# Opening, first batch and tail of an attention and feed-forward kernel rearranged: skewed tail with many buffers, whole-array first projections, v beside v

## The chip, the cores and the metric

The kernel runs on one core of a Trainium2 chip. The metric is the device time in microseconds of one execution, the median of three runs. Five engines work beside one another, each through its own queue in program order: TensorE (PE: matrix products, transposes), VectorE (DVE), ScalarE (ACT), GpSimd (POOL) and SyncE (SP), which issues most transfers (DMA). They meet only through semaphores.

## The reference

Eight sequences of 1024 tokens and 256 columns, 16 heads of 64, all in float32:

```python
def attention(x, q_w, q_b, k_w, k_b, v_w, v_b, l_w, l_b):
    q = einsum('bsd,hpd->bhsp', x, q_w) + q_b      # k and v in the same way
    scores = einsum('bhqp,bhkp->bhqk', q, k) / sqrt(64)
    attn = softmax(scores, axis=2)                 # over the queries, not the keys
    ctx = einsum('bhqk,bhkp->bqhp', attn, v)
    return ctx.reshape(B, S, H * P) @ l_w.T + l_b

def ffn(x, W_r, W_k, W_v, mu_r, mu_k):
    x_prev = shift(x, 1)                           # zeros ahead of token 0
    xr, xk = mu_r * x + (1 - mu_r) * x_prev, mu_k * x + (1 - mu_k) * x_prev
    return sigmoid(xr @ W_r.T) * (square(relu(xk @ W_k.T)) @ W_v.T)

x = x + layernorm(attention(layernorm(x)))
x = x + layernorm(ffn(layernorm(x)))
```

## The kernel before

Heads are taken in pairs, two heads of 64 rows over the 128 partitions. There are 8 batches of 8 pairs, so 64 slots, and in each slot eight blocks of 128 keys. The softmax runs over the queries, which lie in the free dimension: VectorE takes the maximum of a 128x1024 score block of each head, ScalarE the exponential with its sum, and GpSimd scales v by the inverse sum (`scale_v`, buffer v_scaled), before TensorE adds the block to the context (`weighted`). Every product is split: each operand is a high part and a low part in a reduced format (fp32r), and three products high x high, high x low, low x high are summed.

An instruction order written by hand, one per engine, interleaves four pieces of side work into each slot: q and k of the next pair (units 0 to 3), v of one tile of the next batch (`own_v(0)`, `own_v(1)`, evicted by `in_v` into the one buffer v_out and stored to the DRAM scratch v_scr by `store_v`), the transposed x of the next batch, and, later, output projection and feed-forward of a tile of the batch before. `AHEAD` counts let waits start from zero. q/k units and v use 64-row halves of the array, two products side by side (`project_pair`), for which x and w are kept twice, with row halves swapped by transfers (`swap_rows`, `move_w`, `move_xn`).

Slots of batch 0 are called thin (`s.thin`): there is no batch before them, so no projection and no feed-forward. Before slot 0, `first_tiles` loads and normalises eight tiles of batch 0, transposes and splits them, projects v of all eight tiles and q/k of the first pair. At the end of every slot `load_v` fetches the next pair's v once the slot's two v stores have landed.

After the last slot, `last_slot` runs eleven steps in which tile n is projected out, tile n-1 goes through bias, normalisation, residual and y, tile n-2 through mix and feed-forward, tile n-3 through the last normalisation. The buffers att, ff, mix, k_sq and y_t exist once. The last pair's context goes to DRAM and comes back with the others.

Of the kernel before, what the change touches and what calls it, by code (L numbers as in the profile page):

```python
# [5 lines left out]
F32 = mybir.dt.float32  # L6
# [10 lines left out]
def attention_ffn_block(nc, x, wqk, bqk, wv, vb, wl, lb, ffn, mu, out, v_scr, c_scr):  # L17
# [33 lines left out]
    with ExitStack() as ctx:  # L51
# [58 lines left out]
        def sems(names):  # L110
            return [sem(n) for n in names.split()]

        bias_dma, wv_dma, wl_dma, ffn_dma, pool_ready, wv_high, wv_split, weights_high, weights_split = sems(
            "bias_dma wv_dma wl_dma ffn_dma pool_ready wv_high wv_split weights_high weights_split")
# [3 lines left out]
        first_other_dma = sems("first_other_dma0 first_other_dma1")  # L118
# [21 lines left out]
        c_in_dma = sems("c_in_dma0 c_in_dma1")  # L140
        v_out_dma, w_other_dma, xn_other_dma, xt_dma = sems("v_out_dma w_other_dma xn_other_dma xt_dma")
        k_dma = sems("k_dma0 k_dma1")
        c_out_dma, out_dma = sems("c_out_dma out_dma")

# [14 lines left out]
            "sp": ((xt_dma, 32), (v_out_dma, 16), (c_out_dma, 32), (out_dma, 16)),  # L159
# [36 lines left out]
        BIAS_ROW = (1, 2, 0, 1)  # L196
        V_ORDER = (1, 0)
# [18 lines left out]
        class Slot:  # L216


            def __init__(self, i, b, p, par, odd, depth=4, pre=True, xt=True, w=True, qk=True, more=True):
# [6 lines left out]
                self.thin = depth == 0  # L226
# [3 lines left out]
        def walk(fori, first_tiles, slot, last_slot):  # L230
# [21 lines left out]
            last_slot(first, first - 1, first - 2, first - 3, 0, opening=True)  # L252
            with fori(0, 3) as q:
                for par in range(2):
                    last_slot(*(q * 2 + (first + 1 + par - d) for d in range(4)), 1 - par)
            last_slot(first + 7, first + 6, first + 5, first + 4, 1)
            last_slot(None, first + 7, first + 6, first + 5, 0)
            last_slot(None, None, first + 7, first + 6, 1)
            last_slot(None, None, None, first + 7, 0)
# [9 lines left out]
        raw_wv = raw[:, 0:2 * S].rearrange("p (k s c) -> p k s c", k=DC, s=2)  # L269
        raw_wl = raw[:, 2 * S:4 * S].rearrange("p (g d) -> p g d", d=D)  # L270
        raw_x = raw[:, 4 * S:6 * S].rearrange("p (t d) -> p t d", d=D)
        raw_ffn = raw[:, 6 * S:6 * S + 3 * DC * D].rearrange("p (w c) -> p w c", w=3)
# [11 lines left out]
        def first_split(t):  # L284

            return q[:, :, :, :, :] if t < 4 else xt[:, 1]

        def first_bank(t, c):

            return (context, score[1])[t % 2][:, halves(c)]  # L290

        def first_v_out(t):

            return e_ring[:, (4, 5, 0, 1)[t % 4], :]
# [5 lines left out]


# [4 lines left out]
        LAST_OUT, LAST_Y = (score[0][:, 0:D], AT_OUT), score[1][:, 0:D]  # L306

        def context_parts(odd):

            if odd:  # L310
                return [xt[:, B % 2, m, 0, :, :].rearrange("p s (g c) -> p (s g) c", c=P) for m in (HI, LO)]
            return [c_in[:, m, :, :] for m in (HI, LO)]
# [5 lines left out]
        def _(sp):  # L318
# [5 lines left out]
            for r in range(2):  # L324
                for other in range(2):
                    sp.dma_start(raw_wv[head_rows(r), :, other, :],
                                 wv[head_rows(r ^ other), :, halves(r)]).then_inc(wv_dma, 16)
            sp.dma_start(v_bias[:, :], vb.partition_broadcast(P)).then_inc(bias_dma, 16)
            sp.dma_start(qk_bias[:, 0:2, :], bqk).then_inc(bias_dma, 16)
            sp.dma_start(qk_bias[0:Dh, 2, :], bqk[Dh:P, 0, :]).then_inc(bias_dma, 16)  # L330
            sp.dma_start(qk_bias[Dh:P, 2, :], bqk[0:Dh, 0, :]).then_inc(bias_dma, 16)
            sp.dma_start(l_bias[:, :], lb.partition_broadcast(P)).then_inc(bias_dma, 16)
            sp.dma_start(mu_sb[:, :, :], mu).then_inc(bias_dma, 16)
# [45 lines left out]
            def load_context(n, stored, at, odd=0):  # L379
                sp.wait_ge(att_done, at)  # L380
                sp.sem_inc(sp_passed, 1)
                sp.wait_ge(c_out_dma, stored)
                sp.sem_inc(sp_passed, 1)
                for part in (HI, LO):
                    sp.dma_start(context_parts(odd)[part].bitcast(F32), c_scr_tiles[part][n]).then_inc(c_in_dma[odd], 16)
# [9 lines left out]

            def first_tiles():
                load_x(0)
                load_w(0, 0)
                sp.dma_start(raw_wl, wl).then_inc(wl_dma, 16)
                sp.dma_start(raw_ffn, ffn).then_inc(ffn_dma, 16)  # L400
                for g in range(2):
                    sp.wait_ge(first_low, 4 * g + 4)
                    split = first_split(4 * g)
                    swap_rows(split[:, :, :, 1, :], split[:, :, :, 0, :], first_other_dma[g])
                    for other in range(2):
                        sp.dma_start(xt[head_rows(g), 0, :, :, other, :].bitcast(F32),
                                     split[head_rows(g ^ other), :, :, 0, :].bitcast(F32)).then_inc(first_xt_dma, 16)
                    if g == 0:
                        move_w(0)
                load_w(1, 1)  # L410
                for t in range(KT):
# [4 lines left out]
                    if t == 4:  # L416
                        move_k(0, 0, 0)
                    if t == 5:
                        move_k(0, 0, 1)
                for d in first_v_dma:  # L420
                    sp.wait_ge(d, 16 * KT // 4)
                load_v(0, 0)
                move_w(1)
                move_xn(0, 0, 1, 0)

            def slot(s):
                if s.xt:
# [913 lines left out]
```

## Time and profile before

| | |
|---|---|
| median of three runs | 2898.65 us (2897.79 to 2898.69) |
| profiled execution, its own time | 2898.91 us |
| its span | 2896.7 us |
| TensorE busy | 2715.2 us (94%) |
| VectorE busy | 2133.4 us (74%) |
| ScalarE busy | 1724.2 us (60%) |
| GpSimd busy | 925.9 us (32%) |
| moved by DMA | 397.20 MB, mean 137 GB/s |

The busy times are of the profiled execution; the times between span and device time lie outside the program's instructions. A stage is read by its own window, since shares over the whole span mix stages of different limits. Slot 0 begins at about 80 us, the thin slots end at about 490 us, and the tail begins at about 2754 us.

### The profile page before, as it was taken

What the parts mean: (1) busy time and instruction counts of PE and PEld (TensorE: products, weight loads), DVE (VectorE), ACT (ScalarE), POOL (GpSimd) and SP (SyncE); (2) the same over time, 40 slices, a digit from 0 to 9 for tenths busy, and PEclk for the clock granted to TensorE, in tenths of its full rate; (3) what the DMA queues carried; (4) which work ended last, traced back from release to release, by engine and by line L of the source; (5) the groups of instructions that cost most, each with busy time, mean ns of one, the idle gap of its engine ahead of it and who ended that gap; (6) DMA issues with size and microseconds to landing.
All of it is one profiled execution on the core that took longest, in us unless ns stands there. A gap on an engine that the chain in (4) does not pass through costs nothing.

```text
span 2896.7 us, 57544 instructions
## 1 busy us (share of the span) xinstructions
PE 2715.2 (94%) x18176; PEld 1703.9 (59%) x18176; DVE 2133.4 (74%) x3452; ACT 1724.2 (60%) x3022; POOL 925.9 (32%) x1470
## 2 busy tenths in 40 slices
PE   5888888999999999999999999999999999999965
PEld 4444445666666666666656666666666666555464
DVE  3554545788888878887788888888887887777766
ACT  2555555666666666666566666666666666666511
POOL 1222222333333333333333333333333333333222
PEclk8888889999999999999999999999999999999976
DMA  8334345545554555456545554555456544443231
GB/s 206 105 88 119 95 105 149 149 131 158 160 149 133 155 163 151 133 150 166 143 123 162 159 148 133 155 162 147 134 156 162 156 128 134 137 125 109 81 122 45
DMA packets 410877, 397.20 MB, mean 137 GB/s; under 512 B 38880, under 2 KB 366688, under 8 KB 410464
## 3 DMA queue, kind: packets, MB, share of 16 engines
q1 hardware_dynamic: 334816, 351.76, 44.7%
q10 hardware_dynamic: 75776, 41.95, 4.8%
q8 instruction: 141, 2.31, 0.3%
q14 instruction: 144, 1.18, 0.1%
HBM read 141.97 MB, written 109.05 MB: 87 GB/s over the span
## 4 chain that ended last, share of the span: by engine, by line
PE 85%; DVE 5%; issue 4%; DMA 3%; POOL 1%; ACT 1%; SPq 1%; DVEq 0%; POOLq 0%; ACTq 0%
PE context L1134 32%; PE score L1124 25%; PE side L1101 16%; PE side L1070 6%; PE context L1070 4%; DVE neg_max L829 2%; DMA v_pair<-v_scr 1%; DMA v_scr<-v_out 1%; DVE c_out L788 1%; PE side L1076 1%; DVE stats L794 0%; PE context L1150 0%; DVE mix L873 0%; DVE att L800 0%; DMA xt<-xt 0%
## 5 line engine op out<-in xcount | busy, mean ns | idle before, releaser
L645 ACT ACTIVATE e_ring<-score,neg_max 128x1024 f32<-128x1024 f32 x1024 | 1137.0, 1112 | 814.8 <-DVE neg_max L829 813.8
L829 DVE TENSOR_REDUCE neg_max<-score 128x1 f32<-128x1024 f32 x1024 | 1219.7, 1213 | 406.8 <-PE score L1124 406.1
L1134 PE MATMUL context<-e_ring,v_scaled 128*64 128x512 f32 x4096 | 955.6, 609 | 34.9 <-POOL v_scaled L516 34.8
L1124 PE MATMUL score<-q,k_own 64*128 64x512 f32 x3072 | 841.8, 406 | 37.4 <-ACT e_ring L645 32.4
L1124 PE MATMUL score<-q,k_moved 64*128 64x512 f32 x3072 | 840.8, 406 | 2.1 <-ACT e_ring L645 0.5
L1124 PEld LDWEIGHTS score<-q,k_own 64*128 64x128 f32 x3072 | 544.3, 186 | 298.6 <-ACT e_ring L645 205.7
L1134 PEld LDWEIGHTS context<-e_ring,v_scaled 128*64 128x64 f32 x4096 | 276.0, 138 | 583.0 <-issue 524.0
L1124 PEld LDWEIGHTS score<-q,k_moved 64*128 64x128 f32 x3072 | 544.2, 186 | 71.4 <-ACT e_ring L645 12.9
L1101 PE MATMUL side<-xt,w 64*128 64x512 f32 x3072 | 536.4, 389 | 8.6 <-issue 6.1
L516 POOL TENSOR_TENSOR v_scaled<-v_pair,e_inv 128x128 f32<-128x128 f32 x512 | 201.7, 400 | 1008.0 <-DVE e_inv L833 943.5
L1101 PEld LDWEIGHTS side<-xt,w 64*128 64x128 f32 x3072 | 416.8, 185 | 66.3 <-issue 6.5
L1101 PE MATMUL side<-wv_hi,xn 64*128 64x512 f32 x896 | 294.4, 387 | 0.0
L632 ACT ACTIVATE qk_f<-side,qk_bias 128x512 f32<-128x512 f32 x256 | 175.4, 685 | 54.0 <-PE side L1101 50.6
L645 ACT ACTIVATION_READ_ACCUMULATOR e_ring<-score,neg_max 128x1 f32 x1024 | 197.9, 193 | 0.0
L484 POOL TENSOR_TENSOR k_own<-qk_f,k_own 128x512 fp32r<-128x512 f32 x128 | 163.0, 1273 | 87.1 <-ACT k_own L639 87.1
L1070 PE MATMUL side<-wl_hi,c_in 128*128 128x256 f32 x896 | 190.0, 294 | 0.0
L833 DVE RECIPROCAL e_inv<-e_sum 128x2 f32<-128x2 f32 x512 | 81.8, 160 | 138.3 <-ACT e_ring L645 138.1
L490 POOL TENSOR_TENSOR var_eps<-mean_var,eps 128x1 f32<-128x1 f32 x248 | 47.1, 190 | 420.5 <-DVE mean_var L797 420.5
L1101 PEld LDWEIGHTS side<-wv_hi,xn 64*128 64x128 f32 x896 | 164.9, 184 | 17.5 <-issue 0.2
L1101 PE MATMUL side<-wv_lo,xn 64*128 64x512 f32 x448 | 173.3, 387 | 0.0
L484 POOL TENSOR_TENSOR w<-w_raw,w 128x640 fp32r<-128x640 f32 x64 | 99.4, 1554 | 217.7 <-ACT w L626 217.5
L484 POOL TENSOR_TENSOR q<-qk_f,q 128x512 fp32r<-128x512 f32 x128 | 164.1, 1282 | 13.8 <-ACT q L639 11.3
(131 smaller groups left out, 3088.8 us busy)
## 6 DMA issues: line engine op xcount, KB each, us to landing
k_moved<-k_own SPq DMA_DIRECT2D x256, 256.0 KB, 3.7
w<-w SPq DMA_DIRECT2D x128, 320.0 KB, 5.9
v_pair<-v_scr SPq DMA_DIRECT2D x64, 512.0 KB, 5.1
c_scr<-c_out ACTq DMA_DIRECT2D x64, 512.0 KB, 5.8
c_low_scr<-c_out SPq DMA_DIRECT2D x64, 512.0 KB, 5.3
c_in<-c_scr SPq DMA_DIRECT2D x60, 512.0 KB, 3.9
c_in<-c_low_scr SPq DMA_DIRECT2D x60, 512.0 KB, 4.8
v_scr<-v_out SPq DMA_DIRECT2D x112, 256.0 KB, 2.3
```

The source lines that it names most:

```text
L484: return pool.tensor_tensor(out, full, high.bitcast(F32), ALU.subtract)
L490: pool.tensor_tensor(var_eps[:, row:row + 1], mean_var[:, row, 1:2], eps[:, :], ALU.add).then_inc(done, 1)
L516: pool.tensor_tensor(v_scaled[:, kt % E_KEYS, :].rearrange("p (h c) -> p h c", h=2), v_pair[:, par, kt, :].rearrange("p (h c) -> p h c", h=2),
L632: act.activation(qk_f[:, :], AT_QK[u], ACT.Identity, bias=qk_bias[:, BIAS_ROW[u], bass.ds(pair, 1)], scale=Dh ** -0.5 if QK[u][0] == "q" e ...
L645: act.activation(e_ring[:, (2 * kt + h) % (2 * E_KEYS), :], score[h][:, :], ACT.Exp, bias=neg_max[:, kt % 2, h:h + 1], accum_out=e_sum[:, ...
L788: return dve.tensor_tensor(out, full, high_part.bitcast(F32), ALU.subtract)
L829: dve.reduce_max(neg_max[:, kt % 2, h:h + 1], score[h][:, :], AX.X, negate=True).then_inc(max_done, 1)
L833: dve.reciprocal(e_inv[:, kt % E_KEYS, :], e_sum[:, kt % 2, :]).then_inc(inv_done, 1)
L1070: mm = pe.matmul(out, a, b, start=first and k == 0, stop=last and k == len(terms) - 1)
L1101: mm = pe.matmul(bank, a, b, start=k == 0, stop=k == 6 * DC - 1)
L1124: mm = pe.matmul(score[h][:, halves(c)], k[rows, kp, keys], q_tile(qp, par, c)[rows, :], start=term == 0, stop=term == 2)
L1134: mm = pe.matmul(context[head_rows(h), halves(c)], v_scaled[:, kt % E_KEYS, head_rows(h)], e_ring[:, (2 * kt + h) % (2 * E_KEYS), halves(c ...
```

## The change

**Opening.** wv is loaded once in plain layout and split into the buffers c_out and c_in; x of batch 0 is split into one buffer, xt[:, 1], without swapped copies. The first projections contract over 128 rows of the array (`first_qk`, `first_v_tile`) and not over two 64-row halves side by side. v of pair 0 is written by VectorE straight to v_pair (`first_pair`), not fetched from v_scr. w of pair 0 and the q/k biases are loaded from ScalarE's queue. wv_hi and wv_lo in swapped layout are made by eight transfers later on (`move_wv`). wl and the feed-forward weights are loaded, and split, in 14 pieces, one or two of them a thin slot (`load_weights`, `high_weights`, `low_weights`). The first scores are mixed with the last v tiles.

**Thin slots.** TensorE computes unit 2 beside unit 3, and `own_v(0)` beside `own_v(1)`; the v pair is cut in two, half in the third side and half in the fourth. VectorE evicts both at the slot's end.

**Tail.** The last slot's context stays on chip and is used from c_out. The contexts of the other seven pairs and the residual x tiles are loaded into buffers that are free by then (`load_tail`). Every tile has buffers of its own in the eight rows of e_ring; mix, y, ka and their split parts exist twice. The steps are skewed differently: at step k, project k+1, attention normalisation k, mix k-1, feed-forward value k-2, gate and last normalisation k-3, last sum k-4. ScalarE makes the high parts of mix and ka, GpSimd adds the last residual, VectorE keeps the normalisations, and SyncE stores the outputs.

```diff
                 def slot(s):                      # SyncE
+                if s.thin and 1 <= s.p < PAIRS - 1:
+                    load_weights(s.p + 1)
...
                     load_v(s.i + 1, 1 - s.par)
-                store_low_context(s.i, s.b, s.p)
+                    store_low_context(s.i, s.b, s.p)
+                else:
+                    load_tail()
```

```diff
             def slot(s):                          # ScalarE
+                if s.first:
+                    act.wait_ge(first_v_dma[2], 16 * KT // 4)
+                    act.wait_ge(first_v_dma[3], 16 * KT // 4)
                 exps_ahead(s, 3)
...
                 exps_ahead(s, 6)
+                if s.thin:
+                    full_qk(s.i + 1, (s.p + 1) % PAIRS, 3)
                 exps_ahead(s, 7)
-                if not s.thin:
+                if s.thin:
+                    high_qk(s.i + 1, 1 - s.par, 3)
+                else:
                     split_next(s, 3)
```

```diff
             def slot(s):                          # VectorE
-                if s.pre:
+                if s.pre and not s.thin:
                     in_v(s.i, V_ORDER[0])
...
                 keep_low_context(s.i)
                 max_ahead(s, 9, 1)
                 if s.thin:
+                    dve.wait_ge(v_done, v_at(s.i, V_ORDER[1]))
+                    in_v(s.i, V_ORDER[0])
                     in_v(s.i, V_ORDER[1])
                 if s.xt:
                     in_split(s.i + 1)
...
+            def tail():
+                for k in range(T_ATT, SLOTS + 3):
+                    if T_MIX <= k - 2 < SLOTS:
+                        tail_squared(k - 2)
+                    if k < SLOTS:
+                        tail_attention(k)
+                    if k - 1 < SLOTS:
+                        tail_mix(k - 1)
+                    if k < SLOTS:
+                        tail_residual(k)
+                    if T_FF <= k - 3 < SLOTS:
+                        tail_gated(k - 3)
+                    if k < SLOTS:
+                        tail_y(k)
+                    if T_MIX <= k - 2 < SLOTS:
+                        tail_divisor(k - 2)
+                    if T_FF <= k - 3 < SLOTS:
+                        tail_ff_norm(k - 3)
```

```diff
             def third_side(s):                    # TensorE
-                if s.pre:
+                if s.thin:
+                    pe.wait_ge(f_done, f_at(s.i + 1, 3))
+                    pe.wait_ge(xn_other_dma, s.i * 32 + 32)
+                    project_pair(own_v(0), own_v(1), FIRST_STEPS)
+                elif s.pre:
...
             def fourth_side(s):
                 if s.thin:
-                    project_pair(own_v(0), unit_qk(3, s.xt_now), LAST_STEPS)
+                    project_pair(own_v(0), own_v(1), LAST_STEPS)
                 if s.xt:
-                    pe.wait_ge(f_done, f_at(s.i + 1, 3))
+                    if s.thin:
+                        pe.wait_ge(xn_step, xn_at(s.i, "v1"))
+                    else:
+                        pe.wait_ge(f_done, f_at(s.i + 1, 3))
                     transpose_xn(s.i + 1)
```

On VectorE, at the end of slot 0 (neg_max is a maximum, c_out the context's low part, v_out the evicted v, xn the split x tile), before:

```order
L829 TENSOR_REDUCE neg_max<-score 128x1 [waits scores_done]
L788 TENSOR_TENSOR c_out<-context,c_out 128x1024 [waits c_out_dma,c_out_done]
L829 TENSOR_REDUCE neg_max<-score 128x1 [waits scores_done]
L824 TENSOR_TENSOR v_out<-side,v_bias 128x512 [waits v_out_dma,v_done]
L785 CAST xn<-side 128x2x128 [waits xt_dma,v_done,xn_transposed]
L788 TENSOR_TENSOR xn<-side,xn 128x2x128 [waits xn_step]
L833 RECIPROCAL e_inv<-e_sum 128x2 [waits exp_done]
```

and now:

```order
L1055 TENSOR_REDUCE neg_max<-score 128x1 [waits scores_done]
L1014 TENSOR_TENSOR c_out<-context,c_out 128x1024 [waits c_out_dma,c_out_done,wv_rows_dma]
L1055 TENSOR_REDUCE neg_max<-score 128x1 [waits scores_done]
L1050 TENSOR_TENSOR v_out<-side,v_bias 128x512 [waits v_out_dma,v_done] x2
L1011 CAST xn<-side 128x2x128 [waits xt_dma,v_done,xn_transposed]
L1014 TENSOR_TENSOR xn<-side,xn 128x2x128 [waits xn_step]
```

The addition that stood earlier in the slot has moved here, so that two of them, each with a wait for v_out's store, stand one behind the other.

On VectorE, one step in the middle of the tail (att, later a row of e_ring, is the attention output; ff the gated feed-forward output), before:

```order
L844 TENSOR_TENSOR att<-score,l_bias 128x256
L794 BN_STATS stats<-att 128x6
L797 BN_AGGR mean_var<-stats 128x2
L794 BN_STATS stats<-ff 128x6
L797 BN_AGGR mean_var<-stats 128x2
L866 TENSOR_TENSOR mix<-y_t 128x256
L873 SCALAR_TENSOR_TENSOR mix<-mix,mu_sb,y_t 128x128 x4
L785 CAST mix_hi<-mix 128x512
L800 TENSOR_SCALAR ff<-ff,mean_var,rstd 128x256
L905 TENSOR_TENSOR ff<-ff,x 128x256
L800 TENSOR_SCALAR att<-att,mean_var,rstd 128x256
L856 TENSOR_TENSOR x<-att,x_n 128x256
```

and now:

```order
L1283 TENSOR_TENSOR e_ring<-score,l_bias 128x256
L1020 BN_STATS stats<-e_ring 128x6
L1023 BN_AGGR mean_var<-stats 128x2
L1309 TENSOR_TENSOR v_out<-v_scaled 128x256
L1313 SCALAR_TENSOR_TENSOR v_out<-v_out,mu_sb,v_scaled 128x128 x4
L1026 TENSOR_SCALAR e_ring<-e_ring,mean_var,rstd 128x256
L1297 TENSOR_TENSOR e_ring<-e_ring,v_pair 128x256
L1020 BN_STATS stats<-e_ring 128x6
L1023 BN_AGGR mean_var<-stats 128x2
L1331 TENSOR_TENSOR e_ring<-side,e_ring 128x256
L1020 BN_STATS stats<-e_ring 128x6
L1023 BN_AGGR mean_var<-stats 128x2
```

The conversion to mix_hi and the last addition (L785, L905) are gone from VectorE, the normalisation of ff has moved to the end of the step, and the tile's own normalisation follows the mix of the tile before directly.

## Rows read from the trace of the kernel before

**Rows 1.** The page's part 4: shares of the chain that ended last.

```profile
PE 85%; DVE 5%; issue 4%; DMA 3%; POOL 1%; ACT 1%; SPq 1%; DVEq 0%; POOLq 0%; ACTq 0%
```

**Rows 2.** Windows: stretch, busy us and count by engine, granted clock, DMA share, GB/s.

```profile
0.00:81.00 81.00, 43.87 (x282) 35.00 (x282) 32.35 (x62) 18.29 (x29) 11.29 (x22) 0.83 0.76 198
0.00:50.00 50.00, 22.80 (x144) 19.87 (x146) 17.20 (x44) 6.93 (x14) 5.75 (x17) 0.83 0.97 247
81.00:458.00 377.00, 312.56 (x1886) 170.35 (x1888) 193.27 (x261) 207.98 (x343) 85.15 (x123) 0.89 0.39 103
600.00:1000.00 400.00, 399.96 (x2770) 253.67 (x2768) 324.35 (x524) 259.42 (x457) 140.14 (x226) 1.00 0.56 152
2788.20:2866.70 78.50, 51.51 (x299) 48.55 (x297) 54.97 (x133) 10.53 (x30) 24.74 (x48) 0.74 0.22 76
```

**Rows 3.** Timeline of the opening: start, duration, instruction, idle before.

```profile
14.22 0.21 ACT L619 ACTIVATE qk_bias<-qk_bias 128x9 f32<-128x9 f32 x1 [12.07 <-DMA mu_sb<-in_mu]
...
24.75 0.80 PE L1101 MATMUL context<-wv_hi,q 64*128 64x512 f32 x2 [10.06 <-DMA q<-q]
...
43.83 5.43 PE L1101 MATMUL side<-xt,w 64*128 64x512 f32 x24 [6.10 <-issue]
...
81.03 0.50 PE L1124 MATMUL score<-q,k_own 64*128 64x512 f32 x1 [1.28 <-ACT e_ring L645]
```

**Rows 4.** Waits of TensorE, 70 to 460 us: total, times, longest.

```profile
PE context L1134 <- POOL v_scaled L516: 33.5, 8, 4.8
```

**Rows 5.** The chain across the end of slot 0: start, us, what.

```profile
121.38 2.31 DMA v_scr<-v_out
...
123.86 4.66 DMA v_pair<-v_scr
...
129.22 6.20 PE context L1134 x16
135.43 1.58 PE score L1124 x12
137.01 2.72 PE side L1101 x24
139.73 1.36 PE score L1124 x12
141.09 3.58 PE context L1134 x16
...
176.38 3.65 PE context L1134 x7
```

**Rows 6.** Timeline of VectorE at the same slot end.

```profile
120.58 0.68 DVE L824 TENSOR_TENSOR v_out<-side,v_bias 128x512 f32<-128x512 f32 x1
```

**Rows 7.** Groups, 2788.2 to 2866.7: count, busy us, mean ns, idle before.

```profile
L891 DVE RECIPROCAL ff<-ff 128x256 f32<-128x256 f32 x6 | 10.4, 1740 | 0.0
...
L800 DVE TENSOR_SCALAR att<-x,mean_var,rstd 128x256 f32<-128x256 f32 x6 | 4.8, 802 | 2.9 <-POOL rstd L493 2.9
...
L484 POOL TENSOR_TENSOR ka_lo<-k_sq,ka_hi 128x256 fp32r<-128x256 f32 x6 | 4.3, 722 | 0.0
...
L785 DVE CAST mix_hi<-mix 128x512 fp32r<-128x512 f32 x6 | 2.6, 428 | 0.2
...
L905 DVE TENSOR_TENSOR ff<-ff,x 128x256 f32<-128x256 f32 x6 | 2.6, 426 | 0.2
...
L800 DVE TENSOR_SCALAR ff<-ff,mean_var,rstd 128x256 f32<-128x256 f32 x6 | 2.5, 413 | 14.1 <-POOL rstd L493 14.1
...
L785 DVE CAST ka_hi<-k_sq 128x256 fp32r<-128x256 f32 x6 | 1.8, 293 | 0.2
```

**Rows 8.** Timeline of the tail, TensorE and VectorE.

```profile
2764.62 0.55 PE L1070 MATMUL score<-wl_hi,c_in 128*128 128x256 f32 x1 [4.57 <-DMA c_in<-c_low_scr]
...
2788.24 0.41 DVE L844 TENSOR_TENSOR att<-side,l_bias 128x256 f32<-128x256 f32 x1
...
2866.74 0.41 DVE L844 TENSOR_TENSOR att<-side,l_bias 128x256 f32<-128x256 f32 x1
```

More of the change, by code:

```diff
@@ L249, in walk @@
             slot(Slot(first + 7, B - 1, 7, 1, 1, pre=False, xt=False, w=False, qk=False, more=False))
[L252 to L259, printed above, removed]
+            tail()
         def halves(c):
@@ L305, in attention_ffn_block @@
         AT_QK = (side[1][:, :], side[0][:, :], side[0][:, :], side[1][:, :])
[L306 to L312, printed above, removed]
+        FIRST_AT_QK = (context[:, halves(0)], context[:, halves(1)], side[1][:, :], side[0][:, :])
+        FIRST_AT_XN = score[0][:, 0:D]
@@ new lines, in attention_ffn_block, with t_at, t_ring, t_att_tile @@
+        T_FF, T_MIX, T_ATT, T_OUT = (SLOTS - d for d in (11, 10, 9, 8))
+        def t_at(n, first, steps, step):
+            return (n - first) * steps + step
+        def t_ring(n, part):
+            return e_ring[:, n % 8, bass.ts(part, D)]
+        def t_att_tile(n):
+            return t_ring(n, 0)
+        def t_x1_tile(n):
+            return x1[:, n % 2, :] if n < T_ATT else t_ring(n, 1)
+        def t_ff_tile(n):
+            return ff[:, :] if n == T_FF else t_ring(n, 2)
+        def t_sq_tile(n):
+            return t_ring(n, 3).rearrange("p (c t) -> p c t", c=DC)
@@ new lines, in t_y_tile, with t_mix_tile, t_mix_split @@
+        def t_y_tile(n):
+            return v_scaled[:, :, :].rearrange("p k c -> p (k c)")[:, 0:DC * (P + 1)].rearrange(
+                "p (c t) -> p c t", c=DC) if n % 2 else y_t[:, :, :]
+        def t_mix_tile(n):
+            return v_out[:, :].rearrange("p (w c t) -> p w c t", w=2, c=DC) if n % 2 else mix[:, :, :, :]
+        def t_mix_split(n):
+            if n % 2:
+                return [k_moved[0][:, m, :].rearrange("p (w c t) -> p w c t", w=2, c=DC) for m in (HI, LO)]
+            return mix_hi[:, :, :, :], mix_lo[:, :, :, :]
@@ L323, in _ @@
                              x_tiles[4 * g:4 * g + 4].rearrange("n p d -> p n d")).then_inc(first_x_dma[g], 16)
[L324 to L333, printed above, removed]
+            for k in range(DC):
+                sp.dma_start(raw_wv[:, k, :], wv[:, k, :]).then_inc(wv_dma, 16)
+            sp.dma_start(v_bias[:, :], vb.partition_broadcast(P)).then_inc(v_bias_dma, 16)
             def load_x(j):
@@ L613, in _ @@
+            walk(pool.Fori, first_tiles, slot, tail)
         @block.scalar
@@ L1060, in _ @@
+            walk(dve.Fori, first_tiles, slot, tail)
         @block.tensor
@@ L1301 @@
+            walk(pe.Fori, first_tiles, slot, tail)
 def kernel(**inputs):
```

633 lines of the change are left out of this document (452 added, 181 removed).

## The prediction

> **What bounds the kernel now.** I read the page first: the chain that ended last is 85% TensorE [rows 1]. Then the windows by stage [rows 2]: from 600 to 1000 us TensorE is busy for 399.96 of 400 us at full clock. Nothing in that stretch is touched, so the change can only pay or cost at the two ends and in the first batch. There the same view shows idle TensorE time: 37 of the first 81 us, 64 of the 377 us of the first batch's eight slots, and 27 of 78.5 us in six steps of the tail. The profiled execution took 2898.91 us for a span of 2896.7; the median of the three runs is 2898.65, so what I take off the span comes off the median too.
>
> The timeline of the opening [rows 3] shows what the idle time waits for. ScalarE starts at 14.22, when the last of the small loads has landed. TensorE then idles 10.06 us until 24.75 for a copy of q within the on-chip memory (tokens swapped between row halves), and 6.10 us more before 43.83 behind the copies of xt. The third score block of slot 0 starts at 81.03.
>
> The waits of TensorE over the first batch [rows 4] name the scaled v: 33.5 us in 8 waits. The chain of one such slot end [rows 5] shows why. The last v of the slot is evicted by VectorE, its store to DRAM takes 2.31 us, only then is the next slot's v pair loaded (4.66 us), and the weighted sum starts at 129.22. It takes 6.20 us where the same 16 matmuls take 3.58 later, since the array has idled. From 129.22 to 176.38 it is 47.2 us a slot.
>
> In the tail I took six steps between two bias additions of VectorE [rows 8]: (2866.74 - 2788.24) / 6 = 13.08 us each, of which VectorE is busy 54.97 / 6 = 9.16 us [rows 2]. The groups of instructions of that stretch give the length of each kind [rows 7]. The rest is one loop of dependences: mix, mix_hi, GpSimd's mix_lo, the reciprocal root, and back to a normalisation before which VectorE sat idle 14.1 us in six times.
>
> **The opening.** Removed ahead of the first projection: the q and xt half swaps (4 transfers) and the waits for them, the first swap of w, and the 1.8 MB load of wl and ffn, which now come in pieces through the first batch. The q/k bias and w are loaded from ScalarE's queue, so its start at 14.22 moves to about 12. Four high parts and four low parts later (0.3 to 0.4 us each) TensorE can begin at about 15. Its own work up to the third score block stays the same in columns: 24 q/k and 96 v matmuls, at 3.58 / 16 = 0.224 us each from the chain [rows 5], is 26.9 us; two score blocks at 1.36 are 2.7. I add 2.5 us for a first 5 us at half clock (the granted clock is 0.83 over the opening's 81 us, so part of it lies at the lower level) and 1 to 2 for the evictions and maxima among them. So the block starts at about 15 + 33 = 48 instead of 81: 33 us. Against that stand the transfers: by then about 14 MB are asked for (x 1, wv 1, v_bias 0.5, xt 2, v stores 4, moved wv high and low 2, the rest k, w, xn and pieces). At the 198 GB/s of the opening [rows 2] that would be 71 us, at the 247 GB/s of its first 50 us about 57. ScalarE's fourth pair of exponentials overwrites a v buffer and waits for the last v store; it would want to start near 55. I take 3 us of wait, nearer the faster figure as 1.8 MB is gone from the queue and it saturates less: **30 us gained**, with 20 and 36 as ends. The added 128-column copies into v_pair (8, each a quarter as wide as the 0.68 us eviction [rows 6]) lie under the projections.
>
> **The first batch's eight slots.** TensorE's work is the same: q/k beside q/k and v beside v instead of mixed pairs. What moves is the eviction. Before, the first v left in mid slot and only the second at the end. Now both v additions stand at the end, as VectorE's order above shows, and v_out is one buffer: the second addition waits until the first one's store has landed. So at the slot's end come, one after the other: addition 0.68, issue 0.12, store 2.31, and then the old end of the chain again (addition, store, load). The increment is 0.68 + 0.12 + 2.31 + 0.1 = 3.2 us a slot [rows 5, 6], on the chain that already sets the start of the weighted sum: 129.22 becomes about 132.4. Behind the waiting VectorE stand the split of the next x tile, for which TensorE waits before its next scores, and the reciprocal of the sums; both end by 128, inside the longer wait. The weights' pieces add two conversions on ScalarE (about 0.4 each) and two subtractions on VectorE at the same place, also covered; without that cover they would cost 0.8 a slot. The removed late q/k eviction frees ScalarE by 1.3, which releases nothing, as TensorE waits for v. Hence 8 x 3.2 = **26 us lost**. The lower end is 0 (first rival), the upper 35 if each longer idle costs another 1.2 us of slow clock.
>
> **The tail.** Per step VectorE loses mix_hi (0.43), ka_hi (0.29) and the last addition (0.43) [rows 7]: 9.16 - 1.15 = 8.0 us. ScalarE takes the two conversions, GpSimd the addition (0.72, as its subtraction ka_lo of the same width); GpSimd then has 24.74 / 6 + 0.72 = 4.9 us. With eight buffers and stages one step apart, a step's mix no longer waits for its own normalisation. One loop of dependences is left, from y of a tile over its transpose, the feed k product, relu, square, the next bias and moments, and the mix to the next y: my estimate by the lengths in that view is 9.3 us with TensorE at full clock, 10.5 at half, y with 0.80 among them. VectorE alone with small waits comes to about 9. I take 9.8 us a step; seven such steps save 7 x 3.28 = 23. At the tail's start the last pair's context no longer goes out to DRAM and back: TensorE's wait of 4.57 us for it [rows 8] goes, and I let the whole tail start 4.6 us sooner. The end: 30.0 us from the last bias addition at 2866.74 to the end of the span at 2896.7; with the other tiles' 1.74 us reciprocals and norms no longer ahead of it in three places I estimate 25.3. Sum 23 + 4.6 + 4.7 = **32 us gained**, with 22 (11.2 us a step) and 38 (9.0) as ends. The loads of the tail's contexts, 0.9 MB per tile, are issued a slot ahead and hidden; at 76 GB/s the tail's transfers are far from a limit, since the opening moved 247 [rows 2].
>
> **Sum.** -30 + 26 - 32 = -36: 2898.65 - 36 = about 2862 us.
>
> **Rivals.**
> 1. The slots of the first batch do not lengthen. For it speaks that VectorE waits there anyway for scores; against it that the store is already in the chain. The 26 us don't come: 2836. Chance 0.12.
> 2. The opening is bound by transfers: the last v store lands at 71 rather than 58. Then 12 us of the opening's gain are gone: 2874. For it: 198 GB/s over the whole opening. Against it: less traffic. Chance 0.10.
> 3. VectorE and GpSimd get in each other's way in the tail. The normalisation that gives y takes 0.80 us in all six steps, and the same form for ff 0.41 [rows 7]; y comes where GpSimd runs ka_lo. I have counted that for one normalisation; if the additions and mixes with two inputs (3.6 us a step) are held up half the time too, a step becomes 11.6 and 7 x 1.8 = 13 us go: 2875. Chance 0.10. The Trainium skill, SBUF — State Buffer, section "SBUF: two separate sides", says that the two engines' shared port pair is an exclusive lock, which a VectorE operation with two inputs in that memory also takes against a reading GpSimd. By that rule moving the last addition to GpSimd gives back part of what it takes away; for the normalisation the trace agrees, with 0.80 against 0.41 us for one form.
> 4. Slower than before. After the longer idle the array stays at half clock beyond the weighted sum, through the scores, the first projection and the next scores: their 1.58 + 2.72 + 1.36 = 5.7 us [rows 5] double, 8 x 5.7 = 45 us more: 2907. It decides against the change from 4.5 us a slot on. Against it: after the present wait the scores at 135.43 already take their full-clock 1.58. Chance 0.05.
> 5. The three parts cancel within 0.2%: 0.03.
>
> My forecast has 0.60, its own range 2846 to 2877. With the other cases 8 in 10 lie from 2840 to 2882. About 0.2% (6 us) is what a measurement of this kernel can tell from no change. Faster by more than that: 0.60 + 0.12 + 0.10 + 0.10 = 0.92; within it 0.03; slower 0.05.
>
> **What would show it.** The third score block of slot 0 at 46 to 52 us; TensorE's waits for v_scaled in the first batch at 55 to 65 us instead of 33.5, with VectorE waiting about 2.3 us for the v store eight times and 50 us between weighted sums; bias additions of the tail 9 to 10.5 us apart; the stretch from 600 to 1000 unchanged. I am wrong if the first v of a slot is stored before VectorE's last maximum, if the exponentials of slot 0 wait over 10 us for stores, or if a tail step is over 11 us.

## The result, and the profile after

The changed kernel takes 2873.61 us (median of 4 runs, 2871.19 to 2877.12) against 2898.22 for the kernel before on the same chip (2897.66 to 2898.69). The ratio is 0.9916, with a 95% interval of 0.9899 to 0.9933: 24.6 us faster, where I had forecast 36. The profiled execution took 2871.19 us for a span of 2869.2, which is 27.5 us below the span of before; the sums below are made against that span, though this execution lies 2.4 us below the median.

The page first: shares of the chain that ended last. TensorE has the 85% that it had [rows 1]; transfers have 4% instead of 3.

```profile
PE 85%; DVE 5%; DMA 4%; issue 3%; POOL 1%; ACT 1%; SPq 0%; DVEq 0%; POOLq 0%; ACTq 0%
```

Then the windows (stretch, busy us and count by engine, granted clock, DMA share, GB/s), which answer to [rows 2]:

```profile
0.00:50.00 50.00, 36.95 (x174) 28.74 (x174) 31.72 (x71) 17.11 (x31) 12.98 (x24) 1.00 0.84 223
50.00:100.00 50.00, 38.17 (x234) 21.74 (x234) 24.95 (x35) 26.09 (x44) 9.97 (x14) 0.87 0.44 117
600.00:1000.00 400.00, 399.63 (x2770) 252.01 (x2768) 324.25 (x524) 258.79 (x456) 140.22 (x225) 1.00 0.55 152
2781.60:2840.60 59.00, 46.00 (x303) 44.17 (x302) 49.89 (x115) 15.64 (x42) 30.29 (x54) 0.84 0.04 14
2840.60:2869.20 28.60, 12.64 (x56) 11.56 (x56) 17.87 (x40) 5.72 (x15) 12.66 (x22) 0.58 0.07 23
```

The stretch from 600 to 1000 us is what it was. In the first 50 us of the span TensorE is now busy for 36.95 us instead of 22.80. The tail's six steps are the fourth row; its last 28.6 us, at a granted clock of 0.58, are the fifth.

The timeline of the opening (start, duration, instruction, idle before), against [rows 3]:

```profile
12.05 0.21 ACT L800 ACTIVATE qk_bias<-qk_bias 128x9 f32<-128x9 f32 x1 [6.35 <-DMA qk_bias<-in_bqk]
...
16.48 3.03 PE L1366 MATMUL context<-xt,w 128*128 128x512 f32 x12 [0.77 <-DVE xt L1014]
```

```profile
48.17 0.46 PE L1420 MATMUL score<-q,k_own 64*128 64x512 f32 x1 [0.28 <-ACT e_ring L826]
```

```profile
58.28 1.11 ACT L826 ACTIVATE e_ring<-score,neg_max 128x1024 f32<-128x1024 f32 x1 [9.12 <-DMA v_scr<-e_ring]
...
59.53 0.79 PE L1420 MATMUL score<-q,k_own 64*128 64x512 f32 x1 [5.78 <-ACT e_ring L826]
```

ScalarE starts at 12.05, the first projection at 16.48, and the third score block of slot 0 at 48.17 in place of 81.03. But then ScalarE waits 9.12 us for stores from e_ring to v_scr, and TensorE 5.78 us behind it. SyncE's queue in the same stretch, where the duration is that of issuing the group, shows why these stores were late:

```profile
33.76 5.29 SPq L493 DMA_DIRECT2D wv_hi<-c_out  x4
39.10 1.09 SPq L486 DMA_DIRECT2D v_scr<-e_ring  x1
40.30 2.28 SPq L423 DMA_DIRECT2D k_moved<-k_own  x2
42.62 1.26 SPq L486 DMA_DIRECT2D v_scr<-e_ring  x1
43.92 5.01 SPq L493 DMA_DIRECT2D wv_lo<-c_in  x4
48.98 0.98 SPq L486 DMA_DIRECT2D v_scr<-e_ring  x1
50.08 2.35 SPq L423 DMA_DIRECT2D w<-w  x2
52.47 4.50 SPq L486 DMA_DIRECT2D v_scr<-e_ring  x3
```

Single v stores stand between twelve moves: those of the v weights' halves (5.29 and 5.01 us of issuing for four), of the second k and of the second w. The last three stores go out from 52.47 on.

The chain across the end of slot 0 (start, us, what), against [rows 5, 6]:

```profile
93.42 0.61 DVE v_out L1050
...
94.11 2.28 DMA v_scr<-v_out
...
96.49 0.70 DVE v_out L1050
...
97.29 2.59 DMA v_scr<-v_out
...
100.03 5.30 DMA v_pair<-v_scr
...
106.05 6.11 PE context L1430 x16
```

It reads as the prediction wrote it: addition, store, addition, store, load, weighted sum. What TensorE and VectorE waited for between 60 and 470 us (total, times, longest), against [rows 4]:

```profile
PE context L1430 <- POOL v_scaled L648: 36.2, 8, 5.1
PE score L1420 <- DVE xn L1014: 29.5, 8, 5.1
PE side L1372 <- DVE v_out L1050: 16.9, 8, 2.1
```

```profile
DVE v_out L1050 <- DMA v_scr<-v_out: 21.5, 8, 4.1
```

Before, the weighted sum of slot 1 stood at 129.22 and that of slot 8 at 457.57; now they stand at 106.05 and 459.85. So one slot takes (459.85 - 106.05) / 7 = 50.54 us, against 46.91. The c_out subtractions of VectorE, which end slots 0 and 7, give the same distance:

```profile
91.07 1.22 DVE L1014 TENSOR_TENSOR c_out<-context,c_out 128x1024 fp32r<-128x1024 f32 x1
```

```profile
445.47 1.22 DVE L1014 TENSOR_TENSOR c_out<-context,c_out 128x1024 fp32r<-128x1024 f32 x1
```

(445.47 - 91.07) / 7 = 50.63.

The tail, against [rows 7, 8]. These are the first and the last bias addition of seven steps, and one normalisation that gives y, with the sum on GpSimd that starts before it:

```profile
2772.43 0.42 DVE L1283 TENSOR_TENSOR e_ring<-score,l_bias 128x256 f32<-128x256 f32 x1
```

```profile
2846.55 0.72 POOL L769 TENSOR_TENSOR e_ring<-e_ring 128x256 f32<-128x256 f32 x1
2846.62 0.80 DVE L1026 TENSOR_SCALAR e_ring<-e_ring,mean_var,rstd 128x256 f32<-128x256 f32 x1
```

```profile
2840.61 0.42 DVE L1283 TENSOR_TENSOR e_ring<-side,l_bias 128x256 f32<-128x256 f32 x1
```

Seven steps take 68.18 us, 9.74 each (13.08 before); the full-clock ones take 9.2 to 9.4, the two in which TensorE makes the feed k products (k of the feed-forward) at half clock 10.5 and 10.8. From the last bias addition to the end of the span it is 28.6 us (30.0 before). The whole tail, from TensorE's first feed-forward product after the last slot (2754.20 before, 2755.53 now) to the end, takes 113.7 us instead of 142.5.

### The profile page after: what moved, and what is told of

It is laid out like the page before. It is cut to its first block, busy times and chain, and to the rows that moved or that the text cites. A ratio compares the mean times of both kernels' runs of the same rounds, so it can differ in the third digit from the quotient of the medians.

```text
span 2869.2 us, 56969 instructions
## 1 busy us (share of the span) xinstructions
PE 2701.1 (94%) x18056; PEld 1688.3 (59%) x18056; DVE 2131.5 (74%) x3442; ACT 1734.3 (60%) x3055; POOL 936.8 (33%) x1481
## 3 DMA queue, kind: packets, MB, share of 16 engines
q8 instruction: 141, 2.31, 0.3%
## 4 chain that ended last, share of the span: by engine, by line
PE 85%; DVE 5%; DMA 4%; issue 3%; POOL 1%; ACT 1%; SPq 0%; DVEq 0%; POOLq 0%; ACTq 0%
PE context L1430 32%; PE score L1420 25%; PE side L1397 17%; PE side L1366 6%; PE context L1366 5%; DMA v_scr<-v_out 2%; DVE neg_max L1055 1%; DMA v_pair<-v_scr 1%; PE side L1372 1%; DMA v_scr<-e_ring 1%; DVE c_out L1014 1%; DVE v_out L1050 0%; PE context L1445 0%; ACT c_out L864 0%; ACT e_ring L826 0%
## 5 line engine op out<-in xcount | busy, mean ns | idle before, releaser
L1397 PE MATMUL side<-xt,w 64*128 64x512 f32 x3024 | 502.5, 387 | 0.0
L1397 PEld LDWEIGHTS side<-xt,w 64*128 64x128 f32 x3024 | 391.3, 184 | 58.6
L1397 PE MATMUL side<-wv_hi,xn 64*128 64x512 f32 x896 | 273.4, 386 | 0.0
L616 POOL TENSOR_TENSOR w<-w_raw,w 128x640 fp32r<-128x640 f32 x64 | 99.5, 1554 | 248.6 <-ACT w L807 248.6
L616 POOL TENSOR_TENSOR q<-qk_f,q 128x512 fp32r<-128x512 f32 x128 | 164.0, 1282 | 14.1 <-ACT q L820 11.8
L616 POOL TENSOR_TENSOR k_own<-qk_f,k_own 128x512 fp32r<-128x512 f32 x128 | 163.4, 1276 | 6.5 <-ACT k_own L820 6.5
L1397 PEld LDWEIGHTS side<-wv_hi,xn 64*128 64x128 f32 x896 | 153.6, 184 | 16.5
L1397 PE MATMUL side<-wv_lo,xn 64*128 64x512 f32 x448 | 161.0, 386 | 0.0
```

The lines of the kernel that those rows point to most:

```text
L616: return pool.tensor_tensor(out, full, high.bitcast(F32), ALU.subtract)
L1397: mm = pe.matmul(bank, a, b, start=k == 0, stop=k == 6 * DC - 1)
```

## The experiments

Each time is a median beside runs of the kernel before on the same chip (2897.9 to 2900.7 us). The executions of one kernel lie 3 to 11 us apart, so for a small effect I also read the stretch of the profile in which it lies. The **slot period** below is the distance of the c_out subtractions of VectorE at the ends of slots 0 and 7, divided by 7.

| run | us | ratio, 95% | slot period, us |
|---|---|---|---|
| kernel before | 2898.22 | | 46.84 |
| changed kernel | 2873.61 | 0.9899 to 0.9933 | 50.63 |
| v together alone | 2928.76 | 1.0072 to 1.0108 | 50.36 |
| two v buffers | 2856.70 | 0.9836 to 0.9869 | 47.85 |
| load v first | 2836.30 | 0.9765 to 0.9797 | 45.12 |
| both of these | 2815.98 | 0.9699 to 0.9731 | 42.77 |
| old slot order | 2848.10 | 0.9802 to 0.9835 | 46.95 |
| v stores ahead | 2866.87 | 0.9874 to 0.9907 | 50.44 |
| ... and more buffers | 2863.61 | 0.9872 to 0.9905 | 50.32 |
| last sum on VectorE | 2869.99 | 0.9887 to 0.9920 | 50.74 |
| sum after the root | 2873.46 | 0.9889 to 0.9922 | 51.08 |
| four edits | 2805.07 | 0.9670 to 0.9696 | 42.71 |
| ... and filled waits | 2803.64 | 0.9660 to 0.9686 | 42.74 |
| old order, load first | 2802.95 | 0.9664 to 0.9690 | 42.30 |

### The thin slots

**v together alone**: the kernel before, and of the change only the slots.

```diff
-                    project_pair(unit_qk(2, s.xt_now), own_v(1) if s.pre else unit_qk(3, s.xt_now))
+                    project_pair(unit_qk(2, s.xt_now), unit_qk(3, s.xt_now) if alone else own_v(1))
...
+                    dve.wait_ge(v_done, v_at(s.i, V_ORDER[1]))
+                    in_v(s.i, V_ORDER[0])
                     in_v(s.i, V_ORDER[1])
```

> The kernel before, with one part of the change alone: in the first batch's eight slots the two q/k projections stand beside each other, the two v projections too, and both v additions come at the slot's end into the one v_out buffer. Theory: the second addition waits for the first one's store, which lengthens each slot by 3.2 to 3.6 us, so 26 to 29 us in all: ratio to the kernel before 1.009 to 1.010 (about 2926 us). First rival (the slots don't lengthen): within 0.2% of 2898. If the slots lengthen but the store is not the reason, this run reads the same as in the theory; the run with two v buffers tells that apart.

Measured: 28.0 us slower, 3.5 us a slot. This part costs what the theory says, and the first rival (no longer slots) is gone.

**Old slot order**: the same edit taken back in the changed kernel.

> The changed kernel with the first batch's slots in the order of the kernel before (v1 beside q/k unit 2, v0 beside unit 3, the first v addition in mid slot); opening and tail stay as changed. If the three parts add up, the slots give back 26 to 29 us: about 2846 us, ratio to the kernel before 0.982. If the pieces of the weights, which are converted in these slots too, are what lengthened them, or if the old order meets the late transfers of the opening: less than 10 us come back, above 2864.

Measured: 2848.1, so 25.5 us come back, just short of the 26 to 29 expected, and the period is 46.95 against 46.84 in the kernel before. The pieces of the weights, which stay in these slots, lengthened next to nothing.

**Two v buffers**: the cause of the loss.

```diff
+        v_out_b = mix[:, :, :, :].rearrange("p w c t -> p (w c t)")
...
                     in_v(s.i, V_ORDER[0])
-                    in_v(s.i, V_ORDER[1])
+                    in_v(s.i, V_ORDER[1], v_out_b)
```

> The changed kernel, but in the first batch's eight slots the second v addition writes to a second buffer (the tile of the mixes, idle there), so that it doesn't wait for the first one's store. Nothing else moves. Theory (the lost time is that wait): 2.3 to 2.9 us a slot come back, 18 to 24 us in all, about 2851 us. Rival (the two stores share the queue and the next load still starts behind both, or the second store takes as much longer): under 6 us come back, 2868 to 2874.

Measured: 2856.7, so 16.9 us by the medians and 19.8 by the spans; the period falls by 2.78 us. The second addition's wait for the first store was most of the loss. By the medians that is 1 us short of what I had expected of the theory, and far from the rival's 6. About 1.0 us a slot stays over the kernel before. In this run's chain at the end of slot 0 both additions (0.60 and 0.61 us) still stand ahead of the second store, and that takes 2.82 us where the one of before took 2.31.

**Load v first**: is the store needed ahead of the load at all? In slots 0 to 6 the next pair's v was stored in the opening.

```diff
+                if s.thin and s.p < PAIRS - 1:
+                    load_v(s.i + 1, 1 - s.par)
                 if s.pre:
                     for c in V_ORDER:
                         store_v(...)
```

> The changed kernel, but in the first batch's slots 0 to 6 the load of the next slot's v pair, which comes from the part of the scratch that the opening has filled, is issued ahead of the slot's two v stores and doesn't wait for them; slot 7 is as it was. Theory: store and load leave the chain that sets the start of the weighted sum; the x split behind the second addition then ends the wait. 7 to 10 us a slot in seven slots, 50 to 70 us in all: 2805 to 2825 us. If the maxima and the split of the next x tile bound the slot end by nearly as much, only 3 to 5 us a slot come: 2840 to 2852. If the stores are not in the chain at all: 2874.

Measured: 2836.3, 37.3 us gained and 5.5 us a slot. That is neither of my numbers: the store and the load did leave the chain, but another wait took part of their place. The waits of TensorE between 60 and 470 us in this run:

```profile
PE score L1423 <- DVE xn L1017: 29.7, 9, 4.9
PE side L1375 <- DVE v_out L1053: 16.9, 8, 2.1
...
PE context L1433 <- POOL v_scaled L651: 4.2, 1, 4.2
```

The wait for v_scaled is down to one (the last thin slot, whose next v is of batch 1), but the split of the next x tile stands on VectorE behind the second v addition, and that behind the first one's store. TensorE waits 29.7 us for it.

**Both edits.**

> The changed kernel with both edits to the first batch's slots: a second v buffer, and the load of the next v pair ahead of the stores in slots 0 to 6. With the load first alone TensorE waited 29.7 us for the split of the next x tile, which stands on VectorE behind the second v addition and its wait for the store. Theory (the two costs follow one another): with the second buffer that wait goes as well, 20 to 28 us below the run with the load first alone, 2808 to 2816 us. Rival (another wait takes its place, such as maxima or exponentials at the slot's end): less than 10 us below it, above 2826.

Measured: 2815.98, 20.3 below the run before it. The same waits now:

```profile
PE side L1377 <- DVE v_out L1055: 16.9, 8, 2.1
...
PE score L1425 <- DVE xn L1018: 8.3, 9, 1.0
...
PE context L1435 <- POOL v_scaled L652: 5.6, 1, 5.6
```

### The opening

**v stores ahead**: only the order in SyncE's queue changes.

```diff
-                for t in range(2):
-                    store_first_v(t)
-                move_wv(wv_hi, HI)
...
+                for t in range(3):
+                    store_first_v(t)
+                move_k(0, 0, 1)
+                for t in range(3, KT):
+                    store_first_v(t)
+                move_w(1)
+                move_wv(wv_hi, HI)
+                move_wv(wv_lo, LO)
```

> The changed kernel, but in the opening SyncE's queue has the stores of the first v tiles ahead of the moves of the v weights' halves and of the second w (which slot 0 needs later); the buffers are the same. Theory: ScalarE's wait of 9.12 us before exponentials (0,2) came from stores that stood in the queue behind those moves; it falls to about 3 us, and 4 to 6 us are gained: about 2868 us, exponentials (0,2) at 52 to 54 us in place of 58.28. Rival (the transfers themselves are the limit, as in my second case): the stores land no sooner, exponentials (0,2) after 57 us and 2872 to 2875.

```profile
49.81 1.11 ACT L823 ACTIVATE e_ring<-score,neg_max 128x1024 f32<-128x1024 f32 x1 [2.40 <-DVE neg_max L1052]
```

Exponentials (0,2), the third pair of slot 0, start at 49.81 in place of 58.28, and no store is waited for there. The time is 2866.87, 6.7 us less; at the end of slot 0 the profile shows 7.8 less. Some 1.3 of these are not the order's: in this execution the first projection began at 15.14 and not at 16.48, and the runs that leave the opening alone differ by as much (15.33 to 16.60). What is left, 6.5, fits the medians. The transfers were not the limit: the queue's order was.

**More buffers** beside it: v tiles 4 and 5 get buffers of their own.

> As the run with the stores ahead, and the v tiles 4 and 5 of the opening get buffers of their own (the second v pair, and v_out with the mixes' tile), tiles 6 and 7 reuse those of 2 and 3. Theory: VectorE's waits for stores in the opening (2.53 and 1.99 us) go too, and exponentials (0,2) wait only for the first two stores, so they start by 50 us: 8 to 10 us gained over the changed kernel, about 2865 us. Rival (transfers are the limit): under 3 us gained over it.

Measured: 2863.61. By the medians that is 3.3 us, but exponentials (0,2) start at 50.02 and slot 0 ends 0.3 us later than without the buffers, so in the opening they bring nothing. Here the theory failed: reuse of the buffers costs nothing once the stores are issued in time.

### The tail

**Last sum on VectorE**: it tests rival 3.

```diff
+            def tail_sum(n):
+                dve.wait_ge(t_ff_norm, n - T_FF + 1)
+                dve.tensor_tensor(t_ff_tile(n), t_ff_tile(n), t_x1_tile(n), ALU.add).then_inc(t_out, 1)
```

> The changed kernel, but the last sum of each tile in the tail (ff + x1) is made by VectorE behind the normalisation, not by GpSimd. VectorE gets 0.43 us more a step, GpSimd loses 0.72. Theory (the step is set by a loop of dependences with some 1.5 us of room on VectorE): a step grows by 0 to 0.43 us and the end is 0.5 us shorter; 2872 to 2877, and less of it if less stands beside GpSimd. My third rival (the shared port: GpSimd's sum holds VectorE up by as much as it takes): steps get shorter, the mixes' four instructions come back from 1.62 towards 1.14 us, 2866 to 2870.

```profile
2817.89 0.41 DVE L1018 TENSOR_SCALAR e_ring<-e_ring,mean_var,rstd 128x256 f32<-128x256 f32 x1
```

Measured: 2869.99, 3.6 us less although VectorE has 0.43 us more to do in a step. In the profile a step takes 9.34 us instead of 9.74 and the end 27.5 instead of 28.6. The y normalisation takes 0.41 in every step, where it took 0.80 in six of seven (0.65 in the other). The mixes stayed at 1.62, so what I had written of them was wrong: another GpSimd instruction holds them up, which stands beside them in both runs. The changed kernel's rows of one step show which. Three of the four mixes run beside GpSimd's reciprocal root (L738) and take 0.88 us together; the fourth runs beside its subtraction ka_lo (L616) and takes 0.82 by itself:

```profile
2812.85 0.88 DVE L1313 SCALAR_TENSOR_TENSOR v_out<-v_out,mu_sb,v_scaled 128x128 f32<-128x128 f32 x3
2812.94 0.67 POOL L738 TENSOR_TENSOR rstd<-var_eps,neg_half 128x1 f32<-128x1 f32 x1
2813.58 0.74 POOL L616 TENSOR_TENSOR ka_lo<-e_ring,ka_hi 128x256 fp32r<-128x256 f32 x1
2813.64 0.82 DVE L1313 SCALAR_TENSOR_TENSOR v_out<-v_out,mu_sb,v_scaled 128x128 f32<-128x128 f32 x1
```

The last tile's mixes, with GpSimd idle, take 1.14 for all four:

```profile
2851.87 1.14 DVE L1313 SCALAR_TENSOR_TENSOR v_out<-v_out,mu_sb,v_scaled 128x128 f32<-128x128 f32 x4
```

The kernel before had 1.14 for four in each of its six steps; its ka_lo stood beside the normalisation that gives y, which took the 0.80 of [rows 7]. So the new order of the tail has put 0.48 us a step on the mixes. No run moves the subtraction away from them, so what that costs a step is not shown.

**Sum after the root**: the sum stays on GpSimd, but beside VectorE's reciprocal.

> The changed kernel, but in the tail GpSimd makes the last sum of a tile behind the reciprocal root of the next tile's product norm, not ahead of it; so the sum stands beside VectorE's 1.74 us reciprocal in place of the normalisation that gives y. As much work on GpSimd and VectorE as in the changed kernel. Theory (two neighbours in the shared port: y takes 0.80 us beside the sum and 0.41 where the sum is on VectorE): y takes 0.41, a full-clock step goes from 9.43 to about 9.1 and 2 to 3 us are gained: 2869 to 2872. Rival (it is the sum's time in GpSimd's queue, ahead of the next root, that costs): y stays at 0.80 or the steps are shorter with y still at 0.80. If the sum holds the reciprocal up by as much instead, 2873 to 2876 and y at 0.41.

```profile
2804.52 0.41 DVE L1026 TENSOR_SCALAR e_ring<-e_ring,mean_var,rstd 128x256 f32<-128x256 f32 x1
...
2804.84 1.75 DVE L1323 RECIPROCAL e_ring<-e_ring 128x256 f32<-128x256 f32 x1
...
2805.34 0.73 POOL L769 TENSOR_TENSOR e_ring<-e_ring,x 128x256 f32<-128x256 f32 x1
```

The y normalisation is back at 0.41, the reciprocal takes its 1.75 beside the sum (1.74 without it), and a step takes 9.33. So it is the neighbour that costs, and not the sum's time in GpSimd's queue. The whole time shows no gain: 2873.46. Of this one part is seen: in the drain three normalisations now stand beside a sum and take 0.80 to 0.82 each. From the second bias addition to the end the profile has 93.9 us against 96.8. The rest lies ahead of the tail, where the code is the same: slot 7 of the profiled run ended 4.3 us later than in the changed kernel's, and the second bias addition of the tail came 8.0 us later. That is a spread between executions that I have no cause for; the execution shown here is the slowest of its four and the changed kernel's the fastest of its four.

### All together

**Four edits** (two v buffers, load first, stores ahead, sum on VectorE).

> The changed kernel with four of the edits so far together: the stores of the first v tiles ahead in SyncE's queue, the second v buffer and the load ahead of the stores in the first batch's slots, the last sum of the tail on VectorE. If the gains add up (57.6 for the slots' two edits, 6.7 for the queue, 3.6 for the sum, each below the changed kernel's 2873.61): about 2806 us, ratio 0.968. Rival (the opening's earlier slots run into the transfers that have moved behind, the two edits overlap): 2812 or more.

Measured: 2805.07, the sum of the parts within 1 us.

**Filled waits** beside it: unneeded matmuls where TensorE waits in the tail.

```diff
+                if n > T_OUT:
+                    for _ in range(10):
+                        pe.matmul(t_y_bank(n), ffn_hi[:, 0, 0, 0:P], wl_hi[:, 0, :], start=True, stop=True)
                 pe.wait_ge(t_y, n - T_ATT + 1)
```

> As the run with four edits, and in the tail TensorE makes ten unneeded 256-column matmuls (into a bank that the next real product overwrites) ahead of each transpose of y but the first, and ahead of the last two feed v products, where it otherwise waits 1.5 to 3 us. Theory of the drain (the array's half clock in the tail's last 28 us, 0.58 granted, is what mis-sized its end): the feed k products of the last tiles take 1.30 us in place of 2.47, the steps of 10.5 us go back to 9.1: 4 to 7 us gained over the run with four edits. Rival (the clock doesn't follow what stands in such gaps, or the extra work itself delays the transposes): no gain, or 1 to 4 us lost.

The tail's two parts, with four edits and then with the filled waits too:

```profile
2697.00:2775.00 78.00, 60.07 (x410) 58.03 (x409) 64.18 (x155) 21.10 (x57) 33.85 (x62) 0.85 0.10 34
2775.00:2803.00 28.00, 14.27 (x61) 12.80 (x60) 19.52 (x44) 5.72 (x15) 9.12 (x17) 0.50 0.07 25
```

```profile
2697.00:2775.00 78.00, 63.35 (x472) 60.89 (x470) 63.30 (x154) 21.05 (x57) 33.95 (x62) 0.91 0.10 35
2775.00:2803.00 28.00, 16.89 (x101) 15.91 (x100) 21.29 (x47) 6.29 (x17) 9.16 (x17) 0.75 0.07 25
```

The granted clock rises from 0.85 to 0.91 in the steps and from 0.50 to 0.75 in the end. The steps take 9.10 us (9.25 with four edits), the first 9.30 and the other six 9.07 or 9.08, and the end 26.15 us instead of 27.54: 2.4 us of the tail. The medians differ by 1.4 us with overlapping ranges, 2803.64 against 2805.07, so as a gain in time this stays unproven; 4 to 7 us it is not.

**Old order, load first**: the four edits, but the slots' order of the kernel before, and so one v buffer.

> As the run with four edits, but the first batch's slots in the order of the kernel before, so with one v buffer and one addition in mid slot; the load of the next v pair still stands ahead of the second store. It tells whether v beside v was worth anything once the store is out of the chain. If its whole loss was the wait for the store: the same time as the run with four edits within 4 us. With the old order TensorE waited 25.4 us for exponentials and 28.9 for v_scaled; the latter goes with the load, the former stays, and 6 to 15 us remain over the run with four edits: 2812 to 2821 us.

Measured: 2802.95, not 6 to 15 above the four edits but 2 below, within the spread. v beside v was worth nothing here, even with its wait for the store gone. Slot 0 ends 3.6 us later with the old order (88.59 against 85.01), after a wait of TensorE of 3.3 us for a transfer of xn, and each slot behind it is 0.4 us shorter. TensorE's waits for exponentials (25.4 us in both runs with the old order) stand against its waits of 16.9 us ahead of the transposes and 8.3 for xn in the new one.

## Why the prediction was right, and where not

**The opening: 30 forecast, 27 measured** (VectorE's c_out subtraction that ends slot 0 stood at 118.31 and stands at 91.07). The start of ScalarE, 12, and the third score block, 48, came as worked out; the first projection was 1.5 us late. The 2.5 us that I had counted for half clock did not come (granted 1.00 over the first 50 us), so the work between the two took 31.7 us and not 33. The step that failed is the wait for the v stores: I gave it 3 us and expected it at the fourth pair of exponentials. It was 9.12 us and came at the third. I had worked it out from bytes and rates, when what delayed the stores was their place in SyncE's queue behind those twelve moves; the run with the stores ahead gives 6.7 us back by the medians (7.8 in the profile, 1.3 of it from an earlier start) with the same bytes. Rival 2 had the right symptom in part and the wrong cause.

**The slots: 26 lost forecast, 29 measured** (8 x (50.54 - 46.91)). That the wait behind the first store is the cause is shown three ways: 28.0 alone, 25.5 back with the old order, 16.9 to 19.8 back with a second buffer. The increment of 3.2 was somewhat small: VectorE waited for the store up to 4.1 us and 2.7 in the mean, not 2.31. I looked for the whole cost in the wait for v_scaled, 55 to 65 us; it stayed at 36.2, and the lost time stood as TensorE's wait for xn, 29.5, which hangs on the second addition, and for the transposes of x, 16.9, which hang on the first one, now at the slot's end too. I had said that the split of x would be inside the longer wait; it is ahead of it in TensorE's order, and the run with the load first shows it as a cost of its own. These 46.4 us are not all new: there the kernel before waited 24.1 us for exponentials and 7.3 for ScalarE's eviction of q/k, and the changed one waits 10.6 for exponentials, 5.8 of it in the opening. From the end of slot 0 to that of slot 7, before and now:

```profile
118.31:446.19 327.88, 273.63 (x1640) 149.29 (x1639) 166.91 (x226) 178.29 (x294) 72.55 (x105) 0.89 0.39 103
```

```profile
91.07:445.47 354.40, 277.13 (x1640) 151.00 (x1639) 175.04 (x238) 182.35 (x308) 72.61 (x105) 0.86 0.38 99
```

TensorE's idle time grew from 54.3 to 77.3 us, and the same 1640 matmuls took 3.5 us longer at a granted clock of 0.86 instead of 0.89, which makes up the 26.5 us of these seven slots. The first rival falls, and so does the fourth: the weighted sum still takes 6.11 us after the wait, but nothing beyond it doubles.

**The tail: 32 gained forecast, 28.8 measured.** The steps came as forecast, 9.74 for 9.8, so 7 x 3.34 = 23.4, but with some luck: five steps at full clock took 9.2 to 9.4 for an estimate of 9.3, though the mixes in them took 1.62 and not 1.14, which I had not counted, so something else in that loop was shorter than I had it. The start gave 3.9 for 4.6. The term of the end is the one mis-sized: 28.6 us in place of 25.3. Of these 3.3 us, 1.1 go with the sum off GpSimd and some 1.4 with the clock held up (between the two runs with four edits); about 0.8 stays open. Rival 3, VectorE and GpSimd in each other's way, is true in its mechanism and smaller in its price: 0.4 us a step with the sum beside the normalisation that gives y, and 0.48 us more on VectorE for the mixes beside the subtraction, whose price in the step is not shown; not 1.8. The Trainium skill, SBUF — State Buffer, section "SBUF: two separate sides", has the pair of ports that the two engines share as an exclusive lock, which VectorE needs in its two-port modes and, against a GpSimd instruction that reads that memory, for two inputs there. The trace agrees as far as it goes: 0.80 against 0.41 for the normalisation beside the sum and 0.82 against 0.35 for the one mix beside the subtraction, but 1.75 against 1.74 for the reciprocal beside the sum.

**The sum** of the spans: 27.2 gained by slot 0, 29.5 lost over eight slot ends (4.1 at the first, 25.4 over the other seven), 1.0 gained over the slots that are the same, 28.8 gained in the tail, so 27.5; by the medians it is 24.6.

## What to carry to other kernels

When two additions into one buffer move next to each other, the second waits for the store of the first, and everything behind it on that engine does too; a second buffer gave 16.9 us back, and the old order with its single buffer 25.5. With the load moved up both came out alike, 2805 and 2803 us: grouping the products gained nothing, so a change of order has to pay for such a wait. Ask of each wait ahead of a load whether that load needs it: a load of data that has long been in place stood behind fresh stores, and moving it up gave 37 us. For a transfer that is late, read the queue that issues it before its bytes.

## What the runs showed of the hardware that I had not expected

- Issuing is not free in a loaded stretch: four half moves of the v weights kept SyncE's queue busy for 5.29 us, 1.3 each, where the plain loads just before them took 0.43 each, and a transfer behind them waits that long.
- A normalisation of 128x256 on VectorE takes 0.80 us beside a GpSimd addition of two tensors and 0.41 alone; a reciprocal of the same size takes 1.75 and 1.74, so the same neighbour can be harmless one instruction later. One mix of 128x128 takes 0.82 beside a GpSimd subtraction of 128x256, and three take 0.88 together beside a GpSimd root of 128x1.
- Unneeded matmuls in TensorE's waits raised the granted clock of the last 28 us from 0.50 to 0.75, but gave only 1.4 us there.
